# Graph network layers on one core: the dense update path's bias as a reflected constant

**Trace summary.** One profiled execution on the slowest core, in us unless ns is written; L12 is line 12 of the kernel. 1 busy time (PEld: TensorE's weight loads), 2 busy tenths in 40 slices (PEclk: granted clock), 3 DMA queues, 4 the chain that ended last, 5 costly groups with the idle time before them and its releaser, 6 DMA issues.

```text
span 1458.4 us, 26182 instructions
## 1 busy us (share of the span) xinstructions
PE 1167.5 (80%) x6760; PEld 899.6 (62%) x6760; DVE 1024.9 (70%) x4031; ACT 834.5 (57%) x3430; POOL 823.7 (56%) x829
## 2 busy tenths in 40 slices
PE   3999999998999999998588787777727897898720
PEld 2878888877888878886466665666614454554200
DVE  5566666668777777777588887555678787787930
ACT  0555555556777767776366665666734675676410
POOL 6666666665555555550656665554302767777776
PEclk9999999999999999999699998999968999999965
DMA  2566676665666666665455554444424786777721
GB/s 81 176 195 196 196 194 198 194 184 175 217 217 217 217 217 217 217 217 193 127 161 158 178 174 142 142 138 132 138 93 141 227 256 212 239 247 217 235 77 35
DMA packets 162292, 262.06 MB, mean 180 GB/s; under 512 B 34098, under 2 KB 51721, under 8 KB 162144
## 3 DMA queue, kind: packets, MB, share of 16 engines
q1 hardware_dynamic: 130880, 221.25, 45.7%
q0 software_dynamic: 31264, 39.13, 11.9%
HBM read 143.19 MB, written 129.65 MB: 187 GB/s over the span
## 4 chain that ended last, share of the span: by engine, by line
DVE 27%; ACT 22%; issue 18%; another core or an unknown queue 12%; PE 9%; DMA 5%; POOL 5%; SPq 1%; DVEq 0%; POOLq 0%; ACTq 0%
ACT squares L947 9%; ACT squares_e L947 5%; DVE out_st L1251 3%; DVE delta L1367 3%; DVE rows L1261 3%; POOL out L649 3%; PE bank L720 2%; DMA heads_all<-src_cols 2%; DVE bank L1301 2%; DVE y_e L1375 2%; ACT root_z L962 2%; ACT rows L1083 2%; DVE s_z L1246 2%; DVE x_t L1230 2%
## 5 line engine op out<-in xcount | busy, mean ns | idle before, releaser
L720 PE MATMUL bank<-w_yz,x_t 128*128 128x256 f32 x1568 | 409.3, 384 | 0.0
L720 PEld LDWEIGHTS bank<-w_yz,x_t 128*128 128x128 f32 x1568 | 302.1, 193 | 54.5 <-issue 1.1
L947 ACT ACTIVATE squares<-bank 128x256 bf16<-128x256 f32 (+1 forms) x784 | 292.8, 382 | 70.0 <-PE bank L720 38.3
L615 POOL DMA_INDIRECT ring<-y_rows,q_i x196 | 199.4, 1018 | 189.6 <-DMA ring<-src_rows 116.0
L649 POOL DMA_INDIRECT out<-rows,dst_inner x196 | 219.7, 1121 | 139.9 <-issue 74.0
L574 POOL DMA_INDIRECT ring<-in_x,heads_all x196 | 188.3, 961 | 162.4 <-PE bank L726 114.9
L574 POOL DMA_INDIRECT ring<-in_x,src_i x196 | 189.6, 967 | 110.3 <-PE bank L726 47.3
L717 PE MATMUL bank<-bias_yz,ones_b 128*128 128x512 bf16 x392 | 150.9, 385 | 41.5 <-DVE out_st L1251 23.8
L1246 DVE RECIPROCAL s_z<-root_z 128x2 f32<-128x2 f32 x392 | 63.3, 162 | 166.0 <-ACT root_z L962 93.6
L1251 DVE TENSOR_TENSOR out_st<-bank,s_z 128x256 f32<-128x256 f32 x392 | 166.4, 425 | 13.6 <-DVE s_z L1246 0.2
L947 ACT ACTIVATION_READ_ACCUMULATOR squares<-bank 128x1 f32 (+1 forms) x784 | 160.9, 205 | 0.0
(11 more groups left out here) (285 smaller groups left out, 2427.6 us busy)
## 6 DMA issues: line engine op xcount, KB each, us to landing
x_in<-in_x SPq DMA_DIRECT2D x195, 256.0 KB
out<-out_st SPq DMA_DIRECT2D x195, 256.0 KB
src_rows<-delta SPq DMA_DIRECT2D x49, 256.0 KB
y_rows<-y_e SPq DMA_DIRECT2D x49, 256.0 KB
node_rows<-node SPq DMA_DIRECT2D x49, 256.0 KB
h_rows<-delta SPq DMA_DIRECT2D x49, 256.0 KB
ring<-src_rows SPq DMA_DIRECT2D x49, 256.0 KB
ring<-node_rows SPq DMA_DIRECT2D x49, 256.0 KB
```

Source lines behind the costliest of these rows:

```text
L615: pool.indirect_dma_start(tile_of(ring, k, j), None, y_rows.rearrange("p (t d) -> (p t) d", d=D), bass.IndirectOffsetOnAxis(ap=q_i[:, t:t ...
L720: mm = pe.matmul(bank[0:parts, b, j * 256:j * 256 + 256], x_t[:, k % 2, r:r + parts], w_yz[:, :], start=False, stop=True, skip_group_check ...
L947: return nc.scalar.activation(squares_to, in_, ACT.Square, scale=float(D) ** -0.5, accum_out=out1)
```

**Starting point.**

| what | value |
|---|---|
| median of 3 runs | 1473.55 us (1461.46 to 1474.36) |
| profiled execution, its own time | 1460.16 us |
| its span | 1458.4 us |
| TensorE matmul (PE) busy | 1167.5 us, 80% |
| VectorE (DVE) busy | 1024.9 us, 70% |
| ScalarE (ACT) busy | 834.5 us, 57% |
| GpSimd (POOL) busy | 823.7 us, 56% |
| mean granted TensorE clock | 0.942 |

**Reference program.**

```python
def _layernorm(x, axis=-1, eps=1e-05):
    m = jnp.mean(x, axis=axis, keepdims=True)
    v = jnp.var(x, axis=axis, keepdims=True)
    return (x - m) / jnp.sqrt(v + eps)
...
    # L0: messages = concat(x[src], x[dst]) @ W_msg + b_msg; agg = segment_sum(messages, dst)
    #     return concat(x, agg) @ W_upd + b_upd
    # L1: h = x @ W.T, 4 heads of 32; alpha = leaky_relu(a_src[src] + a_dst[dst]), self loops added
    #     e = softmax of alpha over the edges of one dst; out = segment_sum(h[src] * (e + 1), dst)
    x = _layernorm(x + _L0_gnn_ref(x, edge_index, ...), axis=-1)
    x = _layernorm(x + _L1_gnn_ref(x, edge_index, ...), axis=-1)
```

**Change tried.** At setup the y weights of the dense path are reflected (a Householder step in the space of the 128 output features), so that y's bias vector becomes the constant beta in each feature; the norm of y is unchanged by it. ScalarE's square adds beta as its bias, z's bias has beta taken off and VectorE adds it when it scales z. The bias product of a dense half then covers z's columns alone, 256 in two blocks, and comes behind the half's other products. The edge path keeps the weights as they were, in `w_y`.

```diff
@@ -146,12 +146,15 @@
         ones_f = sb("ones_f", [P, P])
         ones_b = sb("ones_b", [P, P], BF16)
         w_yz = sb("w_yz", [P, 2 * D])
+        w_y = sb("w_y", [P, D])
+        beta, beta_q, mirror = sb("beta", [P, 1]), sb("beta_q", [P, 1]), sb("mirror", [P, 4])
         w_m1 = sb("w_m1", [P, D])
         w_m2 = sb("w_m2", [P, D])
         w_ha = sb("w_ha", [P, D + 2 * H])
         w_h, w_a = w_ha[:, 0:D], w_ha[:, D:D + 2 * H]
 
-        bias_yz, bias_y, bias_c = [sb(name, [P, 4 * D], BF16) for name in ("bias_yz", "bias_y", "bias_c")]
+        bias_z = sb("bias_z", [P, 2 * D], BF16)
+        bias_y, bias_c = [sb(name, [P, 4 * D], BF16) for name in ("bias_y", "bias_c")]
 
 
         x_in = sb("x_in", [P, 4, J * D])
@@ -714,12 +718,12 @@
 
                     atleast(pe, out_ready, 2 * n + half - 1)
                     b = YZ_BANK + half
-                    pe.matmul(bank[0:parts, b, :], ones_b[:, 0:parts], bias_yz[:, :], start=True, stop=True)
                     for j in range(2):
                         r = (2 * half + j) * P
-                        mm = pe.matmul(bank[0:parts, b, j * 256:j * 256 + 256], x_t[:, k % 2, r:r + parts], w_yz[:, :],
-                                       start=False, stop=True, skip_group_check=True)
-                    mm.then_inc(yz_made, 1)
+                        pe.matmul(bank[0:parts, b, j * 256:j * 256 + 256], x_t[:, k % 2, r:r + parts], w_yz[:, :],
+                                  start=j == 0, stop=True, skip_group_check=True)
+                    pe.matmul(bank[0:parts, b, :].rearrange("p (j c) -> p j c", j=2)[:, :, D:2 * D], ones_b[:, 0:parts],
+                              bias_z[:, :], start=False, stop=True, skip_group_check=True).then_inc(yz_made, 1)
 
             def transpose4(b, buf):
                 for j in range(ST):
@@ -743,7 +747,7 @@
                 pe.matmul(bank[:, b + 1, :], ones_b[:, :], bias_c[:, :], start=True, stop=True)
                 for j in range(ST):
                     c = slice(j * P, (j + 1) * P)
-                    pe.matmul(bank[:, b, c], e_t[:, s % 2, c], w_yz[:, 0:D], start=False, stop=True, skip_group_check=True)
+                    pe.matmul(bank[:, b, c], e_t[:, s % 2, c], w_y[:, :], start=False, stop=True, skip_group_check=True)
                     mm = pe.matmul(bank[:, b + 1, c], e_t[:, s % 2, c], w_m1[:, :], start=False, stop=True,
                                    skip_group_check=True)
                 mm.then_inc(a2_made, 1)
@@ -808,7 +812,7 @@
                 pe.matmul(bank[:, 6, :], ones_b[:, :], bias_y[:, :], start=True, stop=True)
                 for j in range(ST):
                     c = slice(j * P, (j + 1) * P)
-                    pe.matmul(bank[:, 6, c], e_t[:, s % 2, c], w_yz[:, 0:D], start=False, stop=True, skip_group_check=True)
+                    pe.matmul(bank[:, 6, c], e_t[:, s % 2, c], w_y[:, :], start=False, stop=True, skip_group_check=True)
                     mm = pe.matmul(bank[:, 7, c], e_t[:, s % 2, c], w_m2[:, :], start=True, stop=True)
                 mm.then_inc(e2_made, 1)
 
@@ -943,8 +947,11 @@
 
         @block.scalar
         def _(act):
-            def mean_square(out1, in_, squares_to):
-                return nc.scalar.activation(squares_to, in_, ACT.Square, scale=float(D) ** -0.5, accum_out=out1)
+            act.wait_ge(norm_b_made, 1)
+            nc.scalar.activation(beta[:, :], mirror[:, 0:1], ACT.Sqrt, scale=1.0 / D).then_inc(beta_made, 1)
+
+            def mean_square(out1, in_, squares_to, bias=0.0):
+                return nc.scalar.activation(squares_to, in_, ACT.Square, scale=float(D) ** -0.5, bias=bias, accum_out=out1)
 
             def dense_stats(g):
 
@@ -954,7 +961,7 @@
                     act.wait_ge(yz_made, 2 * n + half + 1)
                     for j in range(2):
                         last = mean_square(q_z[0:parts, half, j:j + 1], bank[0:parts, YZ_BANK + half, j * 256:j * 256 + 256],
-                                           squares[0:parts, half, j, :])
+                                           squares[0:parts, half, j, :], beta_q[0:parts, :])
                     last.then_inc(stats_done, 1)
                     act.wait_ge(stats_done, 2 * n + half + 1)
 
@@ -1175,6 +1182,8 @@
                 dve.wait_ge(att_loaded, 32)
                 v_.tensor_scalar(att_blk[:, 0:H], head_mask, att_col[:, 0:1], None, ALU.mult)
                 v_.tensor_scalar(att_blk[:, H:2 * H], head_mask, att_col[:, 1:2], None, ALU.mult).then_inc(setup_dve, 1)
+                v_.scalar_tensor_tensor(junk[:, :], b_rows, ROOT_EPS * ROOT_EPS, b_rows, ALU.mult, ALU.mult,
+                                        accum_out=mirror[:, 0:1]).then_inc(norm_b_made, 1)
                 make_masks()
 
                 dve.wait_ge(setup_pe, 3)
@@ -1186,6 +1195,18 @@
                 centre(w_zy, w_zy, 3).then_inc(setup_dve, 1)
 
                 dve.wait_ge(setup_dve, 2)
+                dve.wait_ge(beta_made, 1)
+                v_.tensor_scalar(w_y[:, :], w_cx, ROOT_EPS, None, ALU.mult)
+                v_.tensor_scalar(beta_q[:, :], beta[:, :], float(D) ** -0.5, None, ALU.mult)
+                mask_step(v_.tensor_scalar(part[:, 0:D], b_rows, ROOT_EPS, beta[:, 0:1], ALU.mult, ALU.subtract))
+                v_.scalar_tensor_tensor(part[:, D:2 * D], w_y[:, :], 1.0, part[:, 0:D], ALU.mult, ALU.mult,
+                                        accum_out=mirror[:, 1:2])
+                mask_step(v_.scalar_tensor_tensor(part[:, 2 * D:3 * D], part[:, 0:D], 1.0, part[:, 0:D], ALU.mult, ALU.mult,
+                                                  accum_out=mirror[:, 2:3]))
+                mask_step(v_.tensor_scalar(mirror[:, 2:3], mirror[:, 2:3], TINY, -0.5, ALU.max, ALU.mult))
+                mask_step(v_.reciprocal(mirror[:, 3:4], mirror[:, 2:3]))
+                mask_step(v_.tensor_tensor(mirror[:, 1:2], mirror[:, 1:2], mirror[:, 3:4], ALU.mult))
+                mask_step(v_.scalar_tensor_tensor(w_yz[:, 0:D], part[:, 0:D], mirror[:, 1:2], w_y[:, :], ALU.mult, ALU.add))
                 v_.scalar_tensor_tensor(carry_from[:, :], bank[:, 1, 2 * P:3 * P], ends[:, 1:2], upper, ALU.is_equal, ALU.mult)
                 mask_step(v_.tensor_scalar(means[:, 0:1], ends[:, 0:1], 1.0, None, ALU.mult))
                 v_.tensor_scalar(tr[3], upper, -1.0, 1.0, ALU.mult, ALU.add)
@@ -1197,13 +1218,12 @@
 
                 v_.tensor_scalar(w_m1[:, :], bank[:, 2, 0:P], ROOT_EPS, None, ALU.mult)
                 v_.tensor_scalar(w_m2[:, :], bank[:, 2, P:2 * P], ROOT_EPS, None, ALU.mult)
-                v_.tensor_scalar(w_yz[:, 0:D], w_cx, ROOT_EPS, None, ALU.mult)
                 v_.tensor_copy(w_yz[:, D:2 * D], bank[:, 3, 0:P])
                 v_.tensor_copy(w_a[:, :], bank[:, 3, 2 * P:2 * P + 2 * H])
 
 
                 v_.tensor_scalar(part[:, 0:D], b_rows, ROOT_EPS, None, ALU.mult)
-                v_.tensor_copy(part[:, D:2 * D], bank[:, 3, P:2 * P])
+                v_.tensor_scalar(part[:, D:2 * D], bank[:, 3, P:2 * P], beta[:, 0:1], None, ALU.subtract)
                 mask_step(v_.tensor_scalar(part[:, 2 * D:3 * D], bank[:, 2, 2 * P:3 * P], ROOT_EPS, None, ALU.mult))
                 mask_step(v_.tensor_copy(piece, bias_f))
                 mask_step(v_.tensor_scalar(acc_b, piece, ident[:, 0:1], None, ALU.mult))
@@ -1212,11 +1232,10 @@
                 mask_step(v_.scalar_tensor_tensor(acc_b, piece, ident[:, 1:2], acc_b, ALU.mult, ALU.add))
                 mask_step(v_.tensor_tensor(bias_f, bias_rest, piece, ALU.subtract))
                 mask_step(v_.scalar_tensor_tensor(acc_b, bias_f, ident[:, 2:3], acc_b, ALU.mult, ALU.add))
-                for bias, blocks in ((bias_yz, (0, 1)), (bias_y, (0, 0)), (bias_c, (2, 2))):
-                    for c, m in enumerate(blocks):
-                        last = v_.tensor_copy(bias[:, :].rearrange("p (a c) -> p a c", a=2)[:, :, c * D:(c + 1) * D],
-                                              acc_b[:, m * D:(m + 1) * D].rearrange("p (u d) -> p u d", u=1
-                                                                                    ).to_broadcast([P, 2, D]))
+                for bias, m, times in ((bias_z, 1, 2), (bias_y, 0, 4), (bias_c, 2, 4)):
+                    last = v_.tensor_copy(bias[:, :].rearrange("p (a c) -> p a c", a=times),
+                                          acc_b[:, m * D:(m + 1) * D].rearrange("p (u d) -> p u d", u=1
+                                                                                ).to_broadcast([P, times, D]))
                 last.then_inc(weights_ready, 1)
 
             def keep_xt(g):
@@ -1248,7 +1267,7 @@
                 z2 = bank[0:parts, YZ_BANK + half, :].rearrange("p (j c) -> p j c", j=2)[:, :, D:2 * D]
                 s2 = s_z[0:parts, half, :].rearrange("p (j u) -> p j u", u=1).to_broadcast([parts, 2, D])
                 o2 = out_st[0:parts, k, half * 2 * D:(half + 1) * 2 * D].rearrange("p (j d) -> p j d", j=2)
```

(3 more changed lines are left out.)

**Predicted.** TensorE was taken to set the pace in the first two stages. 16 us won there plus 3 in the third, less 2 in the last and 1 in setup, made 16 us off about 1470: 1455 us, range 1439 to 1470.

**After the run.** The kernel now needs 1.2% more time.

The changed kernel takes 1486.84 us, median of 10 runs, against 1470.42 us for 10 runs of the kernel before: a ratio of 1.0124, 95% interval 1.0087 to 1.0161. Measured again later, on another occasion and with only 4 runs of the changed kernel, it was 1.0183 (1.0098 to 1.0269), 1489.39 us against 1468.2. It was forecast to be faster and is slower.

The account below looks back on a forecast made before the run.

Parts of the forecast that it names:

- a term that was set to nothing: ScalarE's dense square reads its bias from a column; the prediction counted no time for it.
- The step on what bounds the kernel: First two stages: TensorE sets the pace; of 21.6 us saved there, three quarters, 16 us, counted as won.
- The saving per product: Bias product of a dense half: 512 columns hold TensorE for 0.22 us, 256 columns an estimated 0.11 us.
- VectorE's form: Third operand in VectorE's scaling: up to 0.06 us each, 24 us in all, hidden in the first stages.
- Setup: The reflection adds about nine small dependent steps to setup, some 2.4 us, of which 1 us is lost.
- The terms for the late stages: Third stage: 3 us won of 13 us of TensorE; last stage: 2 us lost to VectorE's third operand.
- The route given for a slower outcome: Three-operand form on two PSUM blocks far above 0.06 us lengthens late steps: about 1485 us; slower by over 1%: 0.06.

**Why the prediction was wrong.**

**The main cause of the slowdown is a term that was set to nothing.** The prediction summed 16 us of gain to about 1455 us (the sum gives 1454), and said of ScalarE's square that it "reads a bias column, for which I count nothing". The changed kernel took 1486.84 us against 1470.42. With the bias as a column in SBUF each of the 784 dense squares took 471 ns in place of 382, four of them per dense group. With this column alone added to the kernel before, filled with zeros, the square took 470 ns, a step of the second stage (from one copy into `e_t` on ScalarE to the next) 7.50 us in place of 7.14, and the whole kernel 1.0059 of before (1.002 to 1.0097). With the column alone taken out of the changed kernel the ratio to before went from 1.0183 (1.0098 to 1.0269) to 1.0006 (0.9969 to 1.0042), on one chip, and the second stage from 370.6 back to 351.8 us, where the kernel before has 351.7. So the column carries the whole loss inside the change. How much of the loss arises behind the second stage, and why the column alone cost less than its removal gave back, is not shown.

The price stood in the trace of before. From its page (count, then busy us, mean ns): an activation of 2 elements with a bias column, then two of 128 elements, one with scale and bias both from columns, one with neither. Below them, from the rows of line 1049 (shortest, median and longest ns), one of a single element without a column.

```profile
L962 ACT ACTIVATE root_z<-q_z,eps_col 128x2 f32<-128x2 f32 x392 | 116.6, 297 | 12.7
...
L1083 ACT ACTIVATE rows<-bank,shift,rstd 128x128 f32<-128x128 f32 x196 | 74.1, 461 | 32.3 <-DVE shift L1674 14.7
...
L947 ACT ACTIVATE squares_e<-y_e 128x128 bf16<-128x128 f32 x196 | 58.4, 299 | 89.1 <-DVE y_e L1375 83.4
```

```profile
L1049 ACT ACTIVATE eps_col<-eps_col x1: 204/204/204, 1065.2 to 1065.2; 128x1 f32<-128x1 f32 x1
```

297 against 204 ns is 93 ns for one column; 461 against 299 is 81 ns for each of two. The rows of a pair also differ in function, so they gave an estimate, which the 89 ns of the square then bore out. The Trainium skill, page "ScalarE: Activation LUTs", section "What ACT_TABLE_LOAD costs", states about 93 ns for each [128,1] pointer operand of an ACTIVATE. By that page's figure I estimate about 73 us of ScalarE for 784 squares; the trace agrees, with 89 ns each and 70.5 us.

**The step on what bounds the kernel failed too.** The prediction had TensorE set the pace of the first two stages because it was busy for 95% and 92% of them, and booked three quarters of its savings there, 16 us, as time won. The saving per product was sized rightly: the product of 256 columns holds TensorE for 0.11 us where that of 512 holds it for 0.22. With TensorE's part of the change alone, a step of the second stage stayed at 7.14 us and the kernel at 0.9968 of before (0.9932 to 1.0004), where 16 us would have been 0.989. In the second stage a loop sets the step: ScalarE's dense squares and root, then VectorE's scaling, its sums for the edges and `y_e` made of them, then ScalarE's edge squares and its copy into `e_t`. TensorE was busy for most of the step beside that loop, and what it saved became waiting: from 350 to 680 us it was busy for 307.75 us in the kernel before and for 298.73 with the change but for the bias column, and the stage took 351.7 and 351.8 us.

In the first stage the length stayed at 293.3 us in the changed kernel against 293.4, so neither TensorE's saving nor ScalarE's longer squares moved it. ScalarE and VectorE both wait there in each step, on something that the trace gives as "remote". From 100 to 300 us (us in total, times, longest), before and then after:

```profile
ACT delta L975 <- remote: 92.3, 32, 3.3
DVE rows L1261 <- remote: 57.0, 32, 2.1
```

```profile
ACT delta L982 <- remote: 80.9, 32, 2.9
DVE rows L1280 <- remote: 53.3, 32, 1.9
```

In the same 200 us ScalarE was busy with the dense squares for 55.05 us before and for 67.27 after, and its wait became 11.4 us shorter: the squares grew into idle time. What ends that wait no run here says, so what bounds the first stage stays open.

**VectorE's form** was sized rightly (425 to 484 ns, about 0.06 us), but it was said to hide in the first stages. It doesn't in the second: with it alone a step went to 7.20 us, since the second half's scaling lies in the loop. Over 49 steps I estimate 3 us from that, small beside the squares' 0.36 x 49 = 18 us; the whole kernel with it alone, at 0.9968 of before (0.9923 to 1.0012), doesn't show it.

**Setup** was small, as forecast (1 us), but single traces don't fix it: the first product of the edges with `w_m` starts 1.5 us later (33.5 to 35.0) in the first pair of traces, 3.7 us later (33.9 to 37.6) in the second pair, and 1.2 us later (35.1) with the change but for the bias column.

**The terms for the late stages** (3 us won in the third, 2 lost in the last) are neither borne out nor refuted. The third stage took 347.6 and 349.5 us in two traces of the kernel before and 360.3 and 337.8 in two of the changed one.

**The route given for a slower outcome** named VectorE's form, in the late stages, far dearer than 0.06 us. Neither happened: the price was as read, 0.059 us, and the loss comes from ScalarE's square. What the traces show of it lies in the second stage. That the route's 1485 us is near the measured 1486.84 is chance.

**What to carry to other kernels.**

When a change moves an addend from one engine into another's instruction "for free", price the new operand from rows of the same engine that have and lack it: here one column cost ScalarE 89 ns, 784 times, 70 us against the 43 us of engine time (392 x 0.11) that TensorE saved. And a busy share of 92% is no proof that an engine sets the pace. Follow one step from an instruction to its next occurrence. Here the loop of the second stage closed without the engine that got faster, and its gain there was zero; what was added on the loop, 0.42 us, came back in full in the step, 0.41 us. The same longer squares cost nothing in the first stage, where ScalarE had a wait to grow into.

**What the runs showed of the hardware.**

A bias column filled with zeros costs ScalarE the same as one with values, 470 and 471 ns against 382 with the constant, on a 128x256 square from PSUM. VectorE's three-operand form with a column costs 484 against 425 ns on 128x256. The same kernel before took 1470.42, 1495.12 and 1468.2 us on three occasions, so only ratios made beside each other could be compared; the usual step of the second stage, in contrast, stayed within about 0.02 us for like kernels (7.15 and 7.14 before, 7.58 and 7.56 for the change, 7.20 twice for the change but for the bias column).
